# Spreads of the index matrices in three or four parts, later tiles' x loaded behind the first queries, ScalarE's early work spaced over tile 0

## The chip, the cores and the metric

The kernel runs on one core of one Trainium2 chip. TensorE (PE) multiplies matrices, VectorE (DVE), ScalarE (ACT) and GpSimd (POOL) work on rows of 128 partitions, and SyncE (SP) issues most of the transfers, which 16 DMA engines carry out. The metric is the device time of one execution in microseconds (us), as the median of several runs; a profile is one execution more.

## The reference, cut to what matters

```python
x = x + tanh(g_xattn) * xattn(layernorm(x), ctx)      # x: 1024 tokens x 256, ctx: 1024 keys x 256
x = x + tanh(g_ffn)   * ffn(layernorm(x))

def xattn(x, cond):                  # 16 heads of 16
    q = fq_sym(scale * (x @ Wq + bq)); k, v = fq_sym(cond @ Wkv + bkv)   # rounded to integers times a scale
    p = fq_unsigned(softmax(q @ k.T))                                    # 0..255 times a scale
    return (p @ v) @ Wp + bp

def ffn(x):                          # 688 hidden units; each weight is one of 16 table entries
    gate, up = x @ lut[gate_idx].T, x @ lut[up_idx].T
    return (silu(gate) * up) @ lut[down_idx].T
```

## The kernel before, in words

The 1024 tokens are 8 tiles of 128 rows (NT = 8). A unit u is one head of one tile: u = 16 t + h, 128 units in all. PE makes the scores of a unit against all 1024 keys (`scores`, L1000), DVE takes the row minimum of the negated scores (`max_unit`, L812), ACT takes exp and rounds to 16 bits (`exp_unit`, L627), SP transposes the probabilities of two units by one DMA (`transpose_probs`, L333), and PE multiplies them with v six units later (`times_v`, L1026). Score banks are two until unit 34 (TRIPLE), then three. Pair p of units writes one of three buffers, so exp of unit 2p waits until the transposition of pair p - 3 has landed (L622). After unit 34 there are six.

Each engine runs a written-out list: a head (projections of keys, values and of tile 0's queries), then for u in 0..127 its main step and `beside(u)`, the smaller steps hung on that unit.

Weights are decoded beside units 0 to 33. ACT casts the three index matrices to 16 bits (`indices_to_16_bits`, L572), SP stores them to DRAM (`keep_indices`, L346), and reads them back so that every group of partitions holds copies (`spread_indices`, L356): matrix 0 and 2 into `spread[0]`, matrix 1 into `spread[1]`. A spread is issued in two parts by columns, c = 0 and 1, each of three DMAs (rows 0 to 15 to 64 partitions, rows 0 to 7 and 8 to 15 to 32 partitions each). There are 30 pieces: 9 of the gate matrix, 9 of up, 12 of down. At unit u DVE marks piece u - 1 (`mark_places`, L803), at u = i + 2 PE decodes piece i, and at u = i + 3 ACT copies it (`store_parts`, L636) and POOL adds it up into wg, wu or wd (`add_parts`, L475, L477).

SP's queue is in order. Its list in the head: keep(0), spread (0,0), four transpositions of keys (L313), the transposition of tile 0's queries (L325), loads of the index matrices 1 and 2 (L369), spread (0,1), two transpositions of v (L318). In the loop a transposition of a pair follows each odd unit, and behind it, by the unit,

```python
KEEPS = {1: 1, 4: 2}
SPREADS = {3: (1, 0), 7: (1, 1), 11: (2, 0), 17: (2, 1)}
```

and then the transposition of the next tile's queries, 8 units after they are projected: at u = 10 for tile 1, u = 20 for tile 2. `scores` of unit 16 waits for tile 1's queries, and PE issues it while it works on unit 15.

The x of tiles 1 to 7 is loaded by ACT's queue in the head (L568). DVE takes LayerNorm statistics of these seven tiles in the head (`guess_rstd`, L709 to L717), POOL inverts the deviation (`invert_std`, 14 instructions), and ACT normalises, PE transposes and ACT stores them in groups of two tiles beside units 0 to 4 (`norm_x`, `transpose_xn`, `store_xnT`). Tile 1's queries are projected at unit 2 (L964, L966). DVE's `guess_rstd2` and POOL's `newton` (9 steps; DVE's `invert_std2` for the last tile) do the second LayerNorm; at unit 34 PE's first `gate_up` waits for all 30 pieces (L1106).

## Time and profile before

| | us |
|---|---|
| median of 3 runs | 301.27 (300.85 to 302.54) |
| the profiled execution, its own time | 303.22 |
| its span, first to last instruction | 301.1 |
| busy: PE, DVE, ACT, POOL | 244.7, 242.7, 206.7, 157.1 |

The profile shows one execution. The page gives busy times, and the trace gives instructions in order of time; "idle before <-" behind an instruction tells how long its engine waited and what released it. A DMA row of SP shows how long SP was held by issuing it, not when it landed.

### The profile page before, as it was taken

What the parts mean: (1) busy time and instruction counts of PE and PEld (TensorE: products, weight loads), DVE (VectorE), ACT (ScalarE), POOL (GpSimd) and SP (SyncE); (2) the same over time, 40 slices, a digit from 0 to 9 for tenths busy, and PEclk for the clock granted to TensorE, in tenths of its full rate; (3) what the DMA queues carried; (4) which work ended last, traced back from release to release, by engine and by line L of the source; (5) the groups of instructions that cost most, each with busy time, mean ns of one, the idle gap of its engine ahead of it and who ended that gap; (6) DMA issues with size and microseconds to landing.
All of it is one profiled execution on the core that took longest, in us unless ns stands there. A gap on an engine that the chain in (4) does not pass through costs nothing. (4 is left out here: it accounts for less than half of the span.)

```text
span 301.1 us, 7209 instructions
## 1 busy us (share of the span) xinstructions
PE 244.7 (81%) x2672; PEld 170.8 (57%) x2672; DVE 242.7 (81%) x496; ACT 206.7 (69%) x386; POOL 157.1 (52%) x308
## 2 busy tenths in 40 slices
PE   6998038666956739679999999899999999998976
PEld 5753015443634426447657667566756666676965
DVE  3598983999999959858899899799899899873342
ACT  0354059766766657767979979969988989965222
POOL 1458260586378423595367458438448533544320
PEclk9999555855565557659999999999999999999799
DMA  7659998999999999586999999999999999988001
GB/s 264 198 204 206 207 346 204 269 195 227 226 223 172 225 199 168 110 167 151 168 180 242 187 214 179 194 215 193 229 204 179 224 216 195 177 191 158 2 0 35
DMA packets 166550, 56.79 MB, mean 189 GB/s; under 512 B 161522, under 2 KB 164724, under 8 KB 165748
## 3 DMA queue, kind: packets, MB, share of 16 engines
q1 hardware_dynamic: 163936, 54.24, 90.6%
q10 hardware_dynamic: 2580, 2.10, 2.1%
q8 instruction: 21, 0.34, 0.5%
q14 instruction: 13, 0.11, 0.1%
HBM read 13.85 MB, written 2.11 MB: 53 GB/s over the span
## 5 line engine op out<-in xcount | busy, mean ns | idle before, releaser
L812 DVE TENSOR_SCALAR_CACHE_REDUCE ctxT_sb<-S 128x1024 f16<-128x1024 f32 x128 | 152.7, 1218 | 23.3 <-PE S L1000 23.0
L627 ACT ACTIVATE work<-S,ebias 128x1024 uint16<-128x1024 f32 x80 | 88.8, 1113 | 41.2 <-DVE ctxT_sb L812 34.4
L1000 PE MATMUL S<-keysT,qT 64*128 64x512 f16 x256 | 56.3, 439 | 29.5 <-ACT work L627 17.7
L627 ACT ACTIVATE spread<-S,ebias 128x1024 uint16<-128x1024 f32 x48 | 53.1, 1112 | 4.6 <-DVE ctxT_sb L812 4.0
L1000 PEld LDWEIGHTS S<-keysT,qT 64*128 64x128 f16 x256 | 12.4, 95 | 48.9 <-ACT work L627 23.4
L501 POOL TENSOR_TENSOR vT<-vT 128x256 f32<-128x256 f32 x21 | 15.3, 729 | 42.7 <-ACT vT L661 42.7
L803 DVE TENSOR_SCALAR marks<-spread,group_sb 128x1280 bf16<-128x1280 bf16 (+3 forms) x60 | 35.1, 626 | 2.9 <-PE S L1089 2.8
L475 POOL TENSOR_TENSOR parts<-parts 128x160 f32<-128x160 f32 (+3 forms) x30 | 15.5, 516 | 32.2 <-ACT parts L636 26.7
L1058 PE MATMUL B<-yT,wg 128*128 128x128 f32 x144 | 26.2, 307 | 2.5 <-issue 1.8
L1089 PE MATMUL S<-pickers,marks 128*128 128x48 bf16 (+1 forms) x536 | 24.0, 205 | 0.5 <-DVE marks L803 0.4
L1058 PEld LDWEIGHTS B<-yT,wg 128*128 128x128 f32 x144 | 19.6, 197 | 7.2 <-issue 3.6
L1089 PEld LDWEIGHTS S<-pickers,marks 128*128 128x128 bf16 (+1 forms) x536 | 21.3, 111 | 4.0 <-DVE marks L803 2.0
L1058 PE MATMUL B<-yT,wu 128*128 128x128 f32 x144 | 22.7, 281 | 0.0
L1026 PEld LDWEIGHTS A<-vint,spread 128*128 128x128 f16 x384 | 13.2, 96 | 12.2 <-issue 11.9
L1058 PEld LDWEIGHTS B<-yT,wu 128*128 128x128 f32 x144 | 19.8, 199 | 0.0
L1026 PE MATMUL A<-vint,spread 128*128 128x16 f16 x384 | 16.7, 170 | 3.0 <-ACT oT L643 2.3
L1070 PE MATMUL B<-wd,vT 128*128 128x256 f32 x72 | 18.5, 393 | 0.0
L486 POOL TENSOR_SCALAR nt<-rs,var 128x1 f32<-128x1 f32 x21 | 7.2, 343 | 19.3 <-DVE rs L839 17.8
L505 POOL TENSOR_TENSOR vT<-vT 128x256 f32<-128x256 f32 x21 | 15.3, 727 | 1.7
L627 ACT ACTIVATION_READ_ACCUMULATOR work<-S,ebias 128x1 f32 x80 | 15.8, 197 | 0.0
L636 ACT COPY parts<-S 128x480 f32<-128x480 f32 (+3 forms) x30 | 15.3, 508 | 0.0
L1026 PE MATMUL A<-vint,work 128*128 128x16 f16 x224 | 10.0, 172 | 6.5 <-ACT oT L643 5.0
(158 smaller groups left out, 452.3 us busy)
## 6 DMA issues: line engine op xcount, KB each, us to landing
spread<-idx_dram SPq DMA_DIRECT2D x2, 736.0 KB
spread<-idx_dram SPq DMA_DIRECT2D x4, 368.0 KB
spread<-idx_dram SPq DMA_DIRECT2D x2, 688.0 KB
spread<-idx_dram SPq DMA_DIRECT2D x4, 344.0 KB
spread<-idx_dram SPq DMA_DIRECT2D x2, 640.0 KB
spread<-idx_dram SPq DMA_DIRECT2D x4, 320.0 KB
idx_dram<-idx SPq DMA_DIRECT2D x3, 344.0 KB, 7.5
ctxT_sb<-ctxT SPq DMA_DIRECT2D x2, 512.0 KB, 3.9
```

The lines of the kernel that those rows point to most:

```text
L475: pool.tensor_tensor(part(0), part(0), part(1), ALU.add).then_inc(s["sum_step"], 1)
L501: pool.tensor_tensor(gu[:, 1, :], gu[:, 0, :], gu[:, 1, :], ALU.mult).then_inc(s["gated_ready"], 1)
L505: pool.tensor_tensor(h, h, gu[:, 1, :], ALU.mult).then_inc(s["h_ready"], 1)
L627: nc.scalar.activation(probs[pair_buffer(p)][:, j, :], score_buffer(u)[:, :], ACT.Exp, bias=ebias[u % 3][:, :], scale=-1.0, accum_out=psum ...
L636: nc.scalar.copy(parts[i % 2][0:rows, :, 0:cols], decode_bank(i)[0:rows, 0:3 * PARTS].rearrange("p (e c) -> p e c", e=3)[:, :, 0:cols]).th ...
L803: last = nc.vector.tensor_scalar(target, source, group_sb[:, v:v + 1], None, ALU.is_equal)
L812: nc.vector.tensor_scalar(junk[:, u % 2, :], score_buffer(u)[:, :], math.log(PMAX), None, ALU.add, ALU.min, accum_out=ebias[u % 3][:, :]). ...
L1000: last = nc.tensor.matmul(score_buffer(u)[:, c * HALF:(c + 1) * HALF], qT[t % 2][c * R:(c + 1) * R, h, :], keysT[c * R:(c + 1) * R, h, :], ...
L1026: last = nc.tensor.matmul(O[:, h * D:(h + 1) * D], probsT[pair_buffer(p)][:, j, i, :].bitcast(fp16), vint[:, i, h * D:(h + 1) * D], start= ...
L1058: last = nc.tensor.matmul(bank[:, half + j * P:half + (j + 1) * P], w[:, k, c * P:(c + 1) * P], yT[:, k, :], start=(k == 0), stop=(k == CC ...
L1070: last = nc.tensor.matmul(down_bank(p), h[:, c * P:(c + 1) * P], wd[:, c, :], start=(c == 0), stop=(c == FCH - 1))
L1089: last = nc.tensor.matmul(target, hot[i % HOTS][v][:, first:first + rows], pickers[:, v, :, :], start=(v == 0), stop=(v == VP - 1))
```

## The change

- Spreads are cut by `CHUNKS` into 3, 4 and 4 parts instead of 2, 2 and 2, and `SPREADS` places those of matrices 1 and 2 behind units 3, 5, 7, 9 and 12, 15, 18, 21. Those of matrix 0: the first at its old place but half the size, the second ahead of the index loads, the third behind the transpositions of v.
- x of tiles 1 to 7 moves from ACT's queue to SP's, behind tile 0's queries.
- Their statistics move from the head into units 0 (tiles 1, 2) and 3 (tiles 3 to 7); POOL's inversions to unit 1 and, in three steps, units 4 to 6.
- ACT's normalising and storing moves from units 0 to 4 to units 3 to 17 (`X_UNITS`), its casts from units 0 and 1 to 1 and 5. Tile 1's queries are projected at unit 4 instead of 2, so their transposition stands at u = 12 on SP, behind spread (2,0).
- A Newton step of the second LayerNorm takes 2 instructions instead of 3, with one instruction more (`half2`) on DVE ahead of it.
- PE's first `gate_up` waits for the 18 gate and up pieces; the down pieces are waited for at unit 46. POOL clears the padding of each matrix by itself.

```diff
+    CHUNKS = ((0, 2 * PG * C, 5 * PG * C, IC),
+              (0, 2 * PG * C, 4 * PG * C, 6 * PG * C, IC),
+              (0, IC // 4, IC // 2, 3 * IC // 4, IC))
+    SPREADS = {3: (1, 0), 5: (1, 1), 7: (1, 2), 9: (1, 3), 12: (2, 0), 15: (2, 1), 18: (2, 2), 21: (2, 3)}
...
+        X_UNITS = {4: 1, 9: 2, 13: 3, 17: 4}
+        TO_16_BITS = {1: 1, 5: 2}
+
+        LATER = ((1, 3), (3, NT))
...
-            return 2 if n == 1 else (n - 2) * H + 12
+            return 4 if n == 1 else (n - 2) * H + 12
...
-        KEEPS = {1: 1, 4: 2}
-        SPREADS = {3: (1, 0), 7: (1, 1), 11: (2, 0), 17: (2, 1)}
-        HEAD_COLS = (4 * PG * C, 4 * PG * C, IC // 2)
+        KEEPS = {2: 1, 7: 2}
...
             transpose_q(0)
+            sp.dma_start(x_sb[:, 1:NT, :], x.rearrange("(t p) c -> p t c", p=P)[:, 1:NT, :]).then_inc(s["in_x"], 16)
+            spread_indices(0, 1)
             for m in range(1, MATS):
                 sp.dma_start(idx_sb[m], idx[m, :, :]).then_inc(in_idx[m], 16)
-            spread_indices(0, 1)
             for m in V_ORDER:
                 transpose_v(m)
+            spread_indices(0, 2)
...
+                if u == 1:
+                    clear_weights(0)
+                    invert_std(1, *LATER[0], range(3))
+                if u == 2:
+                    clear_weights(1)
+                if u == 6:
+                    clear_weights(2)
                 if 0 <= u - DEC < NP:
                     add_parts(u - DEC)
+                if 4 <= u < 7:
+                    invert_std(2, *LATER[1], [u - 4])
...
-                    pool.tensor_scalar(nt1[:, :], a[:, :], a[:, 0:1], var2[:, 0:1], ALU.mult, ALU.mult).then_inc(s["newton_step"], 1)
-                    pool.wait_ge(s["newton_step"], n + 3 * i + 1)
-                    pool.tensor_scalar(nt2[:, :], nt1[:, :], -0.5, 1.5, ALU.mult, ALU.add).then_inc(s["newton_step"], 1)
-                    pool.wait_ge(s["newton_step"], n + 3 * i + 2)
-                    pool.tensor_scalar(b[:, :], a[:, :], nt2[:, 0:1], 1.0, ALU.mult, ALU.mult).then_inc(s["newton_step"], 1)
+                    pool.tensor_scalar(nt1[:, :], a[:, :], a[:, 0:1], half2[:, 0:1], ALU.mult, ALU.mult).then_inc(s["newton_step"], 1)
+                    pool.wait_ge(s["newton_step"], n + 2 * i + 1)
+                    pool.tensor_scalar(b[:, :], nt1[:, :], 1.5, a[:, 0:1], ALU.add, ALU.mult).then_inc(s["newton_step"], 1)
...
+                if u in X_UNITS:
+                    store_xnT(X_UNITS[u])
+                if u + 1 in X_UNITS:
+                    act.wait_ge(s["shift_ready"], 2 if X_UNITS[u + 1] == 1 else 3)
+                    norm_x(range(*x_group(X_UNITS[u + 1])))
+                if u in TO_16_BITS:
+                    indices_to_16_bits(TO_16_BITS[u])
...
+                if u == 0:
+                    dve.wait_ge(s["in_x"], 16)
+                    guess_rstd(1, 4, *LATER[0])
+                if u == 3:
+                    guess_rstd(2, 10, *LATER[1])
                 i = u - DEC + HOTS
...
-            dve.wait_ge(s["in_x"], 16)
-            guess_rstd(1, 4, 1, NT)
             largest_v(0)
...
-                                pe.wait_ge(s["weights_stored"], NP)
+                                pe.wait_ge(s["weights_stored"], len([q for q in PIECES if q[0] < 2]))
                                 pe.wait_ge(s["x1_ready"], 1)
...
+                        if t == 2:
+                            pe.wait_ge(s["weights_stored"], NP)
                     down(t - 2, range(*DOWN[h]))
```

## Rows read from the trace of the kernel before

**Rows 1.** Busy time by stretch: us, then engines, granted clock, DMA share, GB/s.

```profile
60.00:80.00 20.00, 13.92 (x209) 9.15 (x209) 19.43 (x31) 13.04 (x25) 13.85 (x24) 0.54 1.11 216
...
140.00:272.00 132.00, 125.20 (x1402) 87.91 (x1403) 119.72 (x240) 119.15 (x226) 73.29 (x143) 1.00 1.04 198
```

**Rows 2.** SP's issues in order of time, head: start, time SP is held.

```profile
19.12 2.06 SPq L356 DMA_DIRECT2D spread<-idx_dram  x3
21.23 13.86 SPq L313 DMA_TRANSPOSE keysT<-work  x4
...
31.72 3.37 SPq L313 DMA_TRANSPOSE keysT<-work  x1
35.13 1.57 SPq L325 DMA_TRANSPOSE qT<-qparts  x1
```

**Rows 3.** The same, decode stage.

```profile
55.22 2.06 SPq L356 DMA_DIRECT2D spread<-idx_dram  x3
...
57.81 6.75 SPq L333 DMA_TRANSPOSE zq_both<-work  x1
64.69 2.52 SPq L333 DMA_TRANSPOSE work<-work  x1
...
76.10 2.01 SPq L325 DMA_TRANSPOSE qT<-qparts  x1
```

**Rows 4.** Time from issue to landing: tile 0's queries, tile 1's, and pair 9.

```profile
DMA to landing us min/median/max: 3.7/3.7/3.7
DMA to landing us min/median/max: 4.2/4.2/4.2
DMA to landing us min/median/max: 9.8/9.8/9.8
```

**Rows 5.** DMA share and GB/s of single microseconds (columns as in rows 1).

```profile
41.00:42.00 1.00, 0.00 (x0) 0.00 (x0) 1.00 (x3) 1.00 (x2) 1.00 (x3) 0.50 1.03 407
...
57.00:58.00 1.00, 0.20 (x2) 0.10 (x2) 0.97 (x4) 1.00 (x3) 0.31 (x1) 1.00 0.53 205
...
67.00:68.00 1.00, 0.99 (x27) 0.86 (x24) 1.00 (x3) 0.47 (x1) 0.92 (x2) 0.50 1.14 217
```

**Rows 6.** DVE in the head, in order of time.

```profile
27.35 1.86 DVE L763 TENSOR_TENSOR work<-zq_both,work 128x512 f16<-128x512 f32 x2 [0.66 <-ACT work L590]
31.15 2.38 DVE L709 BATCH_NORM_STATS2 stats<-x_sb 128x6 f32<-128x256 f32 x7
...
34.53 2.34 DVE L778 TENSOR_REDUCE vmax<-vT 128x1 f32<-128x1024 f32 x2
```

**Rows 7.** Units 0, 6 and 16 on DVE, projection and unit 16's scores on PE.

```profile
39.67 1.23 DVE L812 TENSOR_SCALAR_CACHE_REDUCE ctxT_sb<-S 128x1024 f16<-128x1024 f32 x1 [0.89 <-PE S L1000]
...
48.78 2.06 PE L964 MATMUL A<-wq_sb,xnT 128*128 128x256 f32 x4
...
58.42 1.22 DVE L812 TENSOR_SCALAR_CACHE_REDUCE ctxT_sb<-S 128x1024 f16<-128x1024 f32 x1
...
81.73 0.57 PE L1000 MATMUL S<-keysT,qT 64*128 64x512 f16 x2
...
84.29 1.22 DVE L812 TENSOR_SCALAR_CACHE_REDUCE ctxT_sb<-S 128x1024 f16<-128x1024 f32 x1
```

**Rows 8.** The page's group of marks: busy, mean ns of one, idle before.

```profile
L803 DVE TENSOR_SCALAR marks<-spread,group_sb 128x1280 bf16<-128x1280 bf16 (+3 forms) x60 | 35.1, 626 | 2.9 <-PE S L1089 2.8
```

**Rows 9.** Units 24 to 26: ACT and DVE.

```profile
106.44 0.87 DVE L803 TENSOR_SCALAR marks<-spread,group_sb 128x1024 bf16<-128x1024 bf16 x2
...
108.06 1.11 ACT L627 ACTIVATE work<-S,ebias 128x1024 uint16<-128x1024 f32 x1 [4.09 <-DMA work<-work]
...
110.99 1.23 DVE L812 TENSOR_SCALAR_CACHE_REDUCE ctxT_sb<-S 128x1024 f16<-128x1024 f32 x1 [3.67 <-PE S L1000]
```

**Rows 10.** Unit 34 in order of time: PE's first gate_up.

```profile
132.28 1.19 PE L1058 MATMUL B<-yT,wg 128*128 128x128 f32 x4 [1.79 <-issue]
```

**Rows 11.** The chain that ended last: a Newton step's middle instruction.

```profile
285.81 0.17 DVE nt L849
```

More of the change, by code:

```diff
@@ L213, in gated_cross_attention_and_lut_ffn @@
         kept = [sem(f"kept{m}") for m in range(MATS)]
-        in_spread = [[sem(f"in_spread{m}_{c}") for c in range(2)] for m in range(MATS)]
+        in_spread = [[sem(f"in_spread{m}_{c}") for c in range(len(CHUNKS[m]) - 1)] for m in range(MATS)]
         idx_dram = nc.dram_tensor("idx_dram", [MATS, IR, IC], bf16, kind="Internal").ap()
@@ L400, in _, with invert_std @@
                                    pattern=[[-1, P]], channel_multiplier=1).then_inc(s["consts"], 1)
-            def invert_std(g, a, b):
+            def invert_std(g, a, b, steps):
                 n = 12 * g
-                pool.wait_ge(s["var_ready"], g + 1)
                 r, v, w = rstd1[:, a:b], var1[:, a:b], step1[:, a:b]
-                for i in range(3):
+                for i in steps:
                     if i:
                         pool.wait_ge(s["rstd_step"], n + 4 * i)
+                    else:
+                        pool.wait_ge(s["var_ready"], g + 1)
                     pool.tensor_tensor(w, r, r, ALU.mult).then_inc(s["rstd_step"], 1)
@@ L416, in invert_std @@
                     pool.tensor_tensor(r, r, w, ALU.mult).then_inc(s["rstd_step"], 1)
[L417 to L420 removed]
+                if 2 in steps:
+                    pool.wait_ge(s["rstd_step"], n + 12)
+                    pool.tensor_tensor(shift1[:, a:b], mv1[:, a:b, 0], r, ALU.mult).then_inc(s["rstd_ready"], 1)
+                    pool.wait_ge(s["rstd_ready"], g + 1)
+                    pool.tensor_scalar(shift1[:, a:b], shift1[:, a:b], -1.0, 0.0, ALU.mult, ALU.add).then_inc(s["shift_ready"], 1)
             def scale_keys(b):
@@ L521, in beside, with clear_weights @@
                     newton(t - 1)
-            def clear_weights():
-                pool.wait_ge(s["idx16_ready"], MATS)
-                pool.memset(wd[:, FCH - 1, :], 0.0).then_inc(s["cleared"], 1)
-                pool.memset(wg[:, :, F:], 0.0).then_inc(s["cleared"], 1)
-                pool.memset(wu[:, :, F:], 0.0).then_inc(s["cleared"], 1)
-            invert_std(0, 0, 1)
+            def clear_weights(m):
+                pool.wait_ge(s["idx16_ready"], m + 1)
+                rest = (wg[:, :, F:], wu[:, :, F:], wd[:, FCH - 1, :])[m]
+                pool.memset(rest, 0.0).then_inc(s["cleared"], 1)
+            invert_std(0, 0, 1, range(3))
             scale_keys(0)
@@ L788, in mark_places @@
                 m, at, n, rows = PIECES[i]
-                dve.wait_ge(in_spread[m][0], 16 * len(SPREAD_PARTS))
-                if at[1] * F >= HEAD_COLS[m] if m == 2 else (at + n) * C > HEAD_COLS[m]:
-                    dve.wait_ge(in_spread[m][1], 16 * len(SPREAD_PARTS))
+                end = (at + n) * C if m < 2 else (at[1] + n) * F
+                for c, first in enumerate(CHUNKS[m][:-1]):
+                    if first < end:
+                        dve.wait_ge(in_spread[m][c], 16 * len(SPREAD_PARTS))
                 if i >= HOTS:
@@ L836, in guess_rstd2 @@
                 else:
-                    chain(nc.vector.tensor_scalar(var2[:, :], mv2[:, 1:2], EPS, None, ALU.add), "ln_step", n + 3)
-                    chain(nc.vector.tensor_scalar(bits2[:, :], var2[:, :].bitcast(i32), 1, None, ALU.logical_shift_right), "ln_step", n + 4)
+                    nc.vector.tensor_scalar(var2[:, :], mv2[:, 1:2], EPS, None, ALU.add).then_inc(s["ln_step"], 1)
+                    nc.vector.tensor_scalar(half2[:, :], mv2[:, 1:2], -0.5, -0.5 * EPS, ALU.mult, ALU.add).then_inc(s["ln_step"], 1)
+                    dve.wait_ge(s["ln_step"], n + 3)
+                    chain(nc.vector.tensor_scalar(bits2[:, :], var2[:, :].bitcast(i32), 1, None, ALU.logical_shift_right), "ln_step", n + 5)
                     nc.vector.tensor_scalar(rs[0][:, :].bitcast(i32), bits2[:, :], -1.0, float(0x5F3759DF), ALU.mult,
@@ L844, in invert_std2 @@
                 dve.wait_ge(s["magic_ready"], p + 1)
-                n = 0
                 for i in range(3):
                     a, b = rs[i], rs[i + 1]
-                    chain(nc.vector.tensor_scalar(nt1[:, :], a[:, :], a[:, 0:1], var2[:, 0:1], ALU.mult, ALU.mult), "last_newton", n + 1)
-                    chain(nc.vector.tensor_scalar(nt2[:, :], nt1[:, :], -0.5, 1.5, ALU.mult, ALU.add), "last_newton", n + 2)
-                    chain(nc.vector.tensor_scalar(b[:, :], a[:, :], nt2[:, 0:1], None, ALU.mult), "last_newton", n + 3)
-                    n += 3
+                    chain(nc.vector.tensor_scalar(nt1[:, :], a[:, :], a[:, 0:1], half2[:, 0:1], ALU.mult, ALU.mult), "last_newton", 2 * i + 1)
+                    chain(nc.vector.tensor_scalar(b[:, :], nt1[:, :], 1.5, a[:, 0:1], ALU.add, ALU.mult), "last_newton", 2 * i + 2)
                 dve.wait_ge(s["yT_ready"], p)
@@ L863, in result @@
             def result(p):
+                if p == 0:
+                    dve.wait_ge(s["tg_ready"], 1)
                 dve.wait_ge(s["down_ready"], p + 1)
@@ L1130, in beside @@
                 if n is not None:
-                    pe.wait_ge(s["xnT_stored"], X_GROUPS if n > 1 else 2)
+                    pe.wait_ge(s["xnT_stored"], next(g for g in range(X_GROUPS) if n < x_group(g)[1]) + 1)
                     project_q(n)
```

46 lines of the change are left out of this document (15 added, 31 removed).

## The prediction

> **What bounds the kernel now.** I read the busy times by stretch first. From 140 to 272 us PE, DVE and ACT are all over 90% busy [rows 1]; the change touches nothing there. The decode stage, about 40 to 138 us, is different: from 60 to 80 us DVE is 97% busy, ACT 65%, and the DMA share is 1.11, which means that the DMA engines are occupied all the time [rows 1]. So I read SP's queue next. The reader should see that there one issue follows another: a transposition holds SP for 2.0 to 2.5 us when only another transposition is ahead, but 6.75 us when a spread is ahead [rows 3]. The stage thus has two bounds side by side: DVE, and the DMA queue with SP. Where the DMA queue wins, units wait: exp of unit 24 waits 4.09 us for pair 9's transposition, issued behind spread (2,1) and landed after 9.8 us [rows 4], and DVE then idles 3.67 us [rows 9]. The head ends with tile 0's queries, which land at 35.13 + 3.7 = 38.8 us [rows 2, 4]; DVE is ready at 38.8 as well, since it idles 0.89 us before unit 0 at 39.67 [rows 7].
>
> **Prices of the DMA queue.** From the landing of tile 0's queries (38.8) to the landing of tile 1's (76.10 + 4.2 = 80.3) [rows 3, 4] are 41.5 us with a full queue. In it go 8 transpositions (two of v, pairs 0 to 4, the queries), the two index loads of 688 KB, two stores of 344 KB, and spreads of 1472, 1280 and 1472 KB (columns times 128 partitions times 2 bytes), 4.12 MB. At 2.3 us a transposition (between 2.01 and 2.52 of rows 3) is 18.4; the loads at the 407 GB/s of rows 5 are 3.4; the stores at half of that rate 1.6 or so. That leaves 18.1 us, or 4.4 us per MB of spread. A check from both sides: the transposition behind the 1280 KB spread holds SP 6.75 instead of 2.3 us, so 4.5 us, or 6.5 with the issue of 2.06 before it [rows 3]: 3.6 to 5.2 us per MB.
>
> **The change, part by part.**
>
> *The head.* The fourth transposition of keys waits for DVE's split at 27.35 + 1.86 = 29.2 [rows 6]. Before, the queue was behind: 19.12 plus a spread of 1280 KB, then five transpositions [rows 2]. Now that spread is half as large and the x load no longer runs beside the store ahead of it, so I let the fourth go at 29.3. By the time until the next issue, 35.13 - 31.72 = 3.4 us [rows 2], and the queries' 3.7 to land it is 36.4; at 2.3 us for the fourth 35.3. I take 35.9, 2.9 us earlier; if the queue is still late, at least 1.4 us (half of a 1280 KB spread at the lower price is 2.2, of which some is spent on waiting for DVE). DVE drops 3.4 us of statistics (31.15 to 34.53, seven tiles) [rows 6] and is ready at 38.8 - 3.4 = 35.4. So unit 0 starts at 36.65.
>
> *Units 0 to 8.* DVE now has to take the statistics in units 0 and 3. The x load is issued at about 34 behind the queries and needs 2.2 us at 407 GB/s [rows 5] plus some 1 us beyond the queries' landing: 39.1. DVE waits 1.2 us after unit 0. From scores at 35.9 to unit 6: 0.75 to the start, six row minima at 1.2 [rows 7], five pieces of two marks at 0.626 [rows 8], the wait of 1.2, and the statistics: at 0.34 a tile [rows 6], with the small instructions behind them, 1.4 and 2.7. That is 19.5. One wait comes on top: tile 1's projection is now in unit 4, where PE waits for ACT's store of the normalised x and then needs 2.9 us at half clock (2.06 for the first part) [rows 7] before it issues unit 6's scores, 2.2 us late by my chain. Unit 6 then starts at 57.6, against 58.42 [rows 7]. The query scale (three small instructions of DVE, about 1 us) lies before unit 6 in the old order and behind it in the new, so by unit 8 both stand level. What spacing ACT out and the shorter head give, the statistics and the x wait take. I price it at 0; from both sides, -2 (projection wait hidden) to +2 (x lands 2 us later).
>
> *Tile 1's queries.* This is the step on which the forecast hangs. Before, they landed at 80.3 and PE wanted them at 81.73 [rows 3, 4, 7]: 1.4 us to spare. Now their transposition stands two units later on SP, behind pair 5 and behind spread (2,0). Ahead of it, counted from 35.9: the x load 2.2, index loads 3.4, stores 1.6, nine transpositions 20.7, and spreads (0,1), (0,2), all of matrix 1 and (2,0), together 5.42 MB, 23.9. The sum is 51.8: it lands at 87.7. PE, and behind it every engine, stands until then. With nothing queued when pair 5 is ready at about 74, pair 5, the 688 KB spread and the queries would still take 2.3 + 3.0 + 2.3 + 2 to land = 83.6, so some 2 us late even in the best case of a free queue. At 87.7 unit 16's row minimum starts at 88.4 instead of 84.29 [rows 7].
>
> *To unit 26.* Piece 24 at unit 25 now needs spread (2,3), which stands behind pair 10. Behind the queries: pairs 6 to 10 and tile 2's queries, 13.8, and 2.02 MB of spread, 8.9. The same reckoning for before, from 80.3 to pair 9's landing at 108.0, gives 23.3 for a measured 27.7, since SP also waits for the engines; I add 2.9 of those 4.4. It lands at 113.3. The marks take 0.9, and unit 26 starts at 114.2 instead of 110.99: +3.2 us [rows 9]. The stall of unit 24 is gone, but a wait for indices has its place. DVE alone would be there sooner: from 84.29 to the marks' end at 107.3 it idled hardly [rows 7, 9], and 4.1 later is 111.4. So the queue decides here.
>
> *Unit 34.* PE waited until the last down piece was added and started gate_up at 132.28 after 1.79 us of idleness [rows 10]. With 18 pieces to wait for this goes; the shorter Newton chain on POOL (3 instructions less, each at least 0.2 us as on DVE [rows 11]) brings the second LayerNorm's rows 0.8 us earlier. I take 2.2 of the 2.6, with 1.5 and 2.7 as bounds. Everything later waits for this PE work, so it counts in full.
>
> *The tail.* Three instructions of 0.17 + 0.03 go from the last chain [rows 11], one of about 0.17 comes: -0.4 us. In the other tiles `newton` lies beside units and costs nothing either way; if POOL had no slack there it would be 0.8 us a tile.
>
> Sum: +3.2 - 2.2 - 0.4 = +0.6 us on the span of 301.1. The profiled execution took 303.22, 2.0 above the median, so I put the sum on the median: 301.9 us.
>
> The Trainium skill, page "DMA: Bandwidth & Descriptors", section "Bandwidth", says to batch DMAs to a MiB or more, and its fit has a fixed cost of about 2 us in each. The parts here shrink from 320 to 736 KB to 160 to 416 KB. By that rule five more spreads would cost up to 10 us, unless the cost hides behind other queued transfers.
>
> **Rivals.**
>
> *A. The queue keeps up: faster.* If a spread in parts slips in between transpositions (say under 3 us per MB), the queries land by 82 and nothing stands at units 16 and 25. The 3.67 us stall goes [rows 9] and the span loses 3.6 + 2.2 + 0.4 = 6.2: 295.1 us. For it: ACT's waits at units 18 and 24 are caused by the large spreads. Against it: SP is held without a gap behind each spread [rows 3], and bytes before the queries grow. It decides once the price falls below 3.3 us per MB.
>
> *B. Every extra spread costs its issue: slower.* Three more DMAs hold SP 2.06 us. Four more spreads stand ahead of tile 1's queries. Before, this was hidden: while spread (1,1) was issued the DMA share was 1.14, yet before spread (1,0), which waited for its store, it was 0.53 for a microsecond [rows 5]. Between 0 and 8.2 us, half is +4: 306 us. This is also the way in which the skill's rule would show.
>
> *C. The x load lands late*, as in the head before, where it ran beside others. Each us beyond 39.1 would be a us at unit 0, but the queue decides from unit 16 on, so it costs nothing at the end unless A holds. It ends within the forecast's range.
>
> **How the numbers follow.** The forecast (with C) has 0.50, A 0.28, B 0.22. The forecast's own range, from 3.9 to 5.0 us per MB and the bounds above, is 299 to 305: 0.15 faster, 0.45 same, 0.40 slower. A is faster, B slower. Together 0.355, 0.225 and 0.42. Half a per cent, 1.5 us, is about what a measurement of this kernel can tell. For 8 in 10 the range goes to A's time and a little beyond B's: 295.5 to 307.
>
> **What would show it.** Right: PE idle before unit 16's scores with the queries' DMA as releaser, DVE waiting for a spread at unit 25, no wait of exp for a transposition at units 18 and 24, gate_up at unit 34 without waiting for POOL, unit 0 near 36.7. Wrong: no wait for the queries (A), or SP issues with a low DMA share between them (B).

## The result and the profile after

| | before | after |
|---|---|---|
| median, same chip, 4 runs each | 301.9 (300.85 to 304.3) | 308.85 (307.03 to 309.32) |
| the profiled execution, its own time | 303.22 | 308.61 |
| its span | 301.1 | 306.9 |

The ratio is 1.021, 95% interval 1.013 to 1.028: slower by 2.1%, where the forecast was 301.9 us with a range of 295.5 to 307.0. The ratios, here and below, leave out the slow runs (those more than 1.5% above the fastest of their kernel), while the medians count all, so that the two need not agree.

To find the place, I compare the starts of the same units on DVE (the row minimum) in the two traces. The difference of a unit says how far the kernel after is ahead (-) or behind (+) there.

| unit | before | after | difference |
|---|---|---|---|
| 0 | 39.67 | 35.43 | -4.24 |
| 6 | 58.42 | 55.72 | -2.70 |
| 15 | 81.14 | 79.36 | -1.78 |
| 16 | 84.29 | 92.26 | +7.97 |
| 20 | 94.32 | 103.66 | +9.34 |
| 26 | 110.99 | 120.33 | +9.34 |
| 34 | 128.47 | 138.10 | +9.63 |
| 38 | 137.45 | 144.13 | +6.68 |
| 127 | 271.51 | 277.86 | +6.35 |
| end of span | 301.1 | 306.9 | +5.8 |

Between these two traces the loss arises at unit 16 and at unit 20. The busy times of one stretch of the kernel after (columns as in [rows 1]) show the first:

```profile
85.00:92.00 7.00, 0.39 (x2) 0.13 (x2) 0.00 (x0) 0.00 (x0) 0.00 (x0) 0.50 1.06 192
```

From 85 to 92 us DVE, ACT and POOL do nothing while the DMA share is 1.06: the DMA engines are occupied and everything else stands. From 145 to 278 us DVE, ACT and PE are over 90% busy, as they were before [rows 1].

How far can two single traces be compared? The last experiment below edits the kernel before only at unit 34, so that up to there it runs the same code (its profiled execution took 302.79 us, that of the kernel before 303.22). Its unit 16 started at 84.32, as before (84.29), but unit 20 at 99.16 instead of 94.32 and unit 26 at 114.19 instead of 110.99, since exp of unit 18 waited 7.61 us for a transposition and not 2.60:

```profile
97.24 1.11 ACT L627 ACTIVATE work<-S,ebias 128x1024 uint16<-128x1024 f32 x1 [7.61 <-DMA work<-work]
```

So a difference of up to 5 us at units 20 to 26 between two traces is no effect by itself; the medians must bear it out. The loss at unit 16 is clear of this: 92.26 against 84.29 and 84.32.

Now the DMA queue. First SP's issues of the kernel after in order of time (start, time SP is held); the counterpart is [rows 2, 3]:

```profile
29.85 2.59 SPq L334 DMA_TRANSPOSE qT<-qparts  x1
32.49 0.59 SPq L377 DMA_DIRECT2D x_sb<-x  x1
...
58.70 2.04 SPq L365 DMA_DIRECT2D spread<-idx_dram  x3
60.78 3.65 SPq L342 DMA_TRANSPOSE zq_both<-work  x1
...
82.98 2.04 SPq L365 DMA_DIRECT2D spread<-idx_dram  x3
85.07 4.30 SPq L334 DMA_TRANSPOSE qT<-qparts  x1
89.47 2.25 SPq L342 DMA_TRANSPOSE work<-work  x1
92.61 1.77 SPq L342 DMA_TRANSPOSE ctxT_sb<-work  x1
94.48 2.58 SPq L365 DMA_DIRECT2D spread<-idx_dram  x3
...
113.49 2.07 SPq L365 DMA_DIRECT2D spread<-idx_dram  x3
```

Tile 0's queries are issued at 29.85 instead of 35.13 [rows 2], tile 1's at 85.07 instead of 76.10 [rows 3], behind spread (2,0) of 82.98. From issue to landing they took, in this order,

```profile
DMA to landing us min/median/max: 4.9/4.9/4.9
DMA to landing us min/median/max: 6.4/6.4/6.4
```

so they landed at 34.75 and 91.47. PE waited for the second, and DVE behind it:

```profile
91.61 0.61 PE L1019 MATMUL S<-keysT,qT 64*128 64x512 f16 x2 [11.15 <-DMA qT<-qparts]
92.15 0.38 PE L1046 MATMUL A<-vint,ctxT_sb 128*128 128x16 f16 x8
```

```profile
92.26 1.22 DVE L828 TENSOR_SCALAR_CACHE_REDUCE ctxT_sb<-S 128x1024 f16<-128x1024 f32 x1 [9.70 <-PE S L1019]
102.47 1.27 DVE L819 TENSOR_SCALAR marks<-spread,group_sb 128x1024 bf16<-128x1024 bf16 x2 [2.20 <-issue]
119.54 0.88 DVE L819 TENSOR_SCALAR marks<-spread,group_sb 128x1024 bf16<-128x1024 bf16 x2 [3.94 <-DMA spread<-idx_dram]
```

There are three waits of DVE that belong to the change, not two. The first, 9.70 us at unit 16, and the third, 3.94 us for spread (2,3) ahead of unit 26, are those of the forecast. The one in the middle is not. The marks at 102.47 are the first of the down matrix to need spread (2,1), issued at 94.48. In SP's rows that spread stands behind pair 7's transposition, which began only at 92.61 although SP had finished pair 6 at 89.47 + 2.25 = 91.7. What lies between is on PE: the `times_v` that empties the buffer of pair 7's transposition stands behind unit 16's scores in PE's in-order list and ran at 92.15. I read the chain as: late queries, blocked scores, blocked `times_v`, blocked transposition, late spread, and a second wait. Its own share is small: SP waited 0.8 us for PE there. The spread was late above all because it stood behind unit 15 in SP's list, and the list of pieces makes this worse: pieces 18 to 23 each read columns of the whole first half of the down matrix (JG = 8 of 16 blocks), so the marks of piece 18 wait for (2,0) and (2,1) together. Cutting that half in two could not let its first reader start sooner, and it put the second quarter four units behind the place of the whole half before. The 4.09 us of exp at unit 24 for a transposition [rows 9] is gone.

In unit 34 PE's first `gate_up` starts without a wait before it (1.79 us in [rows 10]):

```profile
139.79 1.22 PE L1078 MATMUL B<-yT,wg 128*128 128x128 f32 x4
```

In the Newton chain at the end a step has two instructions where three stood [rows 11]: 0.28 us (L865) at 291.91 and 0.23 us (L866) at 292.22.

### The profile page after: what moved, and what is told of

Same layout as the page of the kernel before. It is cut to its first block and busy times, and to the rows that moved or that the text cites. A ratio compares the mean times of both kernels' runs of the same rounds, so it can differ in the third digit from the quotient of the medians.

```text
span 306.9 us, 7271 instructions
## 1 busy us (share of the span) xinstructions
PE 244.0 (80%) x2672; PEld 171.3 (56%) x2672; DVE 240.4 (78%) x504; ACT 206.8 (67%) x386; POOL 156.7 (51%) x301
## 5 line engine op out<-in xcount | busy, mean ns | idle before, releaser
L819 DVE TENSOR_SCALAR marks<-spread,group_sb 128x1280 bf16<-128x1280 bf16 (+3 forms) x60 | 32.4, 581 | 8.2 <-DMA spread<-idx_dram 3.9
L1109 PE MATMUL S<-pickers,marks 128*128 128x48 bf16 (+1 forms) x536 | 25.6, 210 | 3.3 <-DVE marks L819 3.3
L1109 PEld LDWEIGHTS S<-pickers,marks 128*128 128x128 bf16 (+1 forms) x536 | 22.8, 115 | 7.9 <-DVE marks L819 4.0
L498 POOL TENSOR_SCALAR nt<-rs,half 128x1 f32<-128x1 f32 x21 | 7.2, 342 | 19.2 <-DVE rs L857 17.8
L1046 PEld LDWEIGHTS A<-vint,ctxT_sb 128*128 128x128 f16 x224 | 7.9, 100 | 10.5 <-issue 8.8
```

The lines of the kernel that those rows point to most:

```text
L819: last = nc.vector.tensor_scalar(target, source, group_sb[:, v:v + 1], None, ALU.is_equal)
L1046: last = nc.tensor.matmul(O[:, h * D:(h + 1) * D], probsT[pair_buffer(p)][:, j, i, :].bitcast(fp16), vint[:, i, h * D:(h + 1) * D], start= ...
L1109: last = nc.tensor.matmul(target, hot[i % HOTS][v][:, first:first + rows], pickers[:, v, :, :], start=(v == 0), stop=(v == VP - 1))
```

## The experiments

Each is named with its median, its ratio to the kernel before in runs of the same chip with the 95% interval, and the median of before there. "After" and "before" name the kernels that were edited. Starts of units are those of DVE in the profiled execution; the start of unit 0 differs by up to 3.8 us between kernels whose heads are the same, so small differences are read from the queries' or unit 0's time on, and those of units 20 to 26 with the caution above.

### After, tile 1's queries ahead of spread (2,0) in unit 12

```diff
-                if u in SPREADS:
-                    spread_indices(*SPREADS[u])
                 n = queries_at(u - 8)
                 if n is not None:
                     transpose_q(n)
+                if u in SPREADS:
+                    spread_indices(*SPREADS[u])
```

> The changed kernel with one swap on SP: at u = 12 the transposition of tile 1's queries is issued ahead of spread (2,0), not behind it. Theory Q (the queries are late because of the bytes queued ahead of them on SP): the 688 KB spread cost 85.07 - 82.98 = 2.1 us of issue and made the next transposition hold SP 4.30 instead of some 2.3 us, so the queries land about 3.5 us sooner, DVE's wait before unit 16 falls from 9.7 to about 6.2 us, and the time falls by 3 to 4 us, to about 305.3. Theory S (splitting itself costs, at each spread's issue): the same swap takes one issue of 2.1 us from ahead of the queries, so 2 us. Theory D (DVE's statistics and waits in tile 0 cost the time): no change within 1 us.

Measured: 308.69 us, 1.016 (1.006 to 1.026; before 302.08), span 307.4. Unit 0 was 1.7 us later than in the kernel after, unit 16 started at 89.62 (-2.6) with an idle time of 4.67 us instead of 9.70. But unit 20 started at 102.25 and unit 26 at 120.10, 0.2 before the kernel after. The queries came sooner and nothing was won, where 3 to 4 us had been expected: what unit 16 gained was lost again ahead of units 20 and 26, whose marks waited 3.81 us for (2,1) and 5.10 for (2,3), instead of 2.20 and 3.94.

### After, the queries in unit 9, ahead of spread (1,3)

```diff
-                n = queries_at(u - 8)
+                n = 1 if u == 9 else queries_at(u - 8) if u > 12 else None
```

This is again moved ahead of the spread.

> The changed kernel with the transposition of tile 1's queries at u = 9 of SP's list, behind pair 4 and ahead of spread (1,3); nothing else moves. Theory Q: it is issued at about 76.4 and lands at about 81, scores of unit 16 wait under 2 us, unit 16 starts near 82.5 (before: 84.29, changed: 92.26). The later waits for indices remain (DVE at unit 20 or 25 for matrix 2), since the same bytes are ahead of spread (2,3); the time falls by 5 to 9 us, to 300 to 304. Theory S: the queries come early too, but the eleven issues still cost, so the time stays above the kernel before, at 304 or more. Theory D: above 306.

Measured: 305.25 us (10 runs), 1.008 (1.003 to 1.012; before 302.08), span 302.4. SP issued the queries at 75.72, and unit 16 started at 81.87 without a wait, 2.4 us before [rows 7]. Then DVE stood at the marks of piece 18:

```profile
99.01 0.88 DVE L819 TENSOR_SCALAR marks<-spread,group_sb 128x1024 bf16<-128x1024 bf16 x2 [6.85 <-issue]
```

Unit 20 started at 99.80, unit 26 at 117.54. So the queries in unit 9 are worth some 3.6 us of the median, and the rest of the loss stays. It lies ahead of unit 20 at spread (2,1), which SP issued at 93.35, 1.1 us before the kernel after, and ahead of unit 26 at (2,3), where the marks waited 4.99 us. Spread (2,1) is late for its own sake, not only through the blocked `times_v`.

### After, matrix 1 in two parts

```diff
-              (0, 2 * PG * C, 4 * PG * C, 6 * PG * C, IC),
+              (0, 4 * PG * C, IC),
-    SPREADS = {3: (1, 0), 5: (1, 1), 7: (1, 2), 9: (1, 3), 12: ...
+    SPREADS = {5: (1, 0), 9: (1, 1), 12: ...
```

> The changed kernel with matrix 1 spread in two parts behind u = 5 and 9 (1280 and 1472 KB) instead of four behind 3, 5, 7, 9: the same bytes ahead of tile 1's queries, six DMAs fewer, the first part one pair later. Theory S: each spread saved gives back 2.06 us of SP, so the queries land about 4 us sooner and the time falls by about 4. Theory Q (the price goes by bytes, about 5 us per MB, whatever the parts): the queries land within 1 us of 91.5, and the time stays within 1 us of the changed kernel's 308.9; exp may wait for a transposition once or twice for up to 2 us in units 6 to 14.

Measured: 307.0 us, 1.010 (1.000 to 1.021; before 302.08), span 303.0. The queries were issued at 83.92, unit 16 started at 90.26, 2.0 us sooner for two spreads fewer and the same bytes, and unit 26 at 117.92, 2.4 sooner. From the landing of tile 0's queries to that of tile 1's it took 54.6 instead of 56.7 us. By this pair of traces a spread more costs about 1.0 us of the queue, half of its 2.06 us of issue; but two traces of the same list differ by more than these 2.1 us (below), so it is not shown. The median lies between the two theories, 4 us less and no change.

### Before, the new parts and places alone

```diff
+    CHUNKS = ((0, 2 * PG * C, 5 * PG * C, IC),
+              (0, 2 * PG * C, 4 * PG * C, 6 * PG * C, IC),
+              (0, IC // 4, IC // 2, 3 * IC // 4, IC))
+    SPREADS = {3: (1, 0), 5: (1, 1), 7: (1, 2), 9: (1, 3), 12: (2, 0), 15: (2, 1), 18: (2, 2), 21: (2, 3)}
...
-        SPREADS = {3: (1, 0), 7: (1, 1), 11: (2, 0), 17: (2, 1)}
-        HEAD_COLS = (4 * PG * C, 4 * PG * C, IC // 2)
...
+            spread_indices(0, 2)
```

Spread (0,2) is issued behind the transpositions of v, and the queries stay at unit 10.

> The kernel before with the new parts and their places alone (3, 4, 4 parts); x, statistics, ScalarE's work and tile 1's queries (u = 10, ahead of spread (2,0)) as before. Theory Q: ahead of the queries stand the same bytes as before but 640 KB that moved from ahead of tile 0's queries to behind them; tile 0's start about 2 us sooner, tile 1's land within 1.5 us of before's 80.3, no long wait at unit 16; exp's waits at units 18 and 24 (2.6 and 4.1 us) shrink, and a wait for spread (2,3) at unit 25 comes instead: 300 to 303. Theory S: five more issues of 2.06 us make it 305 or more. A third view, that the parts alone do what they are for: 297 to 299.

Measured: 310.18 us, 1.019 (1.004 to 1.033; before 302.08), span 308.0. Unit 16 started at 85.03 with 2.73 us of idleness, and then both waits for spreads are there, the two rows of DVE:

```profile
99.10 0.88 DVE L807 TENSOR_SCALAR marks<-spread,group_sb 128x1024 bf16<-128x1024 bf16 x2 [6.07 <-issue]
...
118.15 0.88 DVE L807 TENSOR_SCALAR marks<-spread,group_sb 128x1024 bf16<-128x1024 bf16 x2 [6.31 <-DMA spread<-idx_dram]
```

Unit 20 started 5.6 and unit 26 8.0 us after those of the kernel before; against the other trace of the same code (99.16 and 114.19) it is 0.7 and 4.8. This one part makes the kernel slower by 8.1 us in the medians, 1.9% in the ratio: about the whole change's 2.1%, with intervals that overlap. The moved x load, the spaced ACT and the rest are not needed for the loss. Of the theories only the one with 305 us or more holds in its number, and it is the waits for two late parts, not eleven issues as such, that the trace shows.

### After with the two parts and their old places

```diff
-    CHUNKS = ((0, 2 * PG * C, 5 * PG * C, IC),
-              (0, 2 * PG * C, 4 * PG * C, 6 * PG * C, IC),
-              (0, IC // 4, IC // 2, 3 * IC // 4, IC))
-    SPREADS = {3: (1, 0), 5: (1, 1), 7: (1, 2), 9: (1, 3), 12: (2, 0), 15: (2, 1), 18: (2, 2), 21: (2, 3)}
+    CHUNKS = ((0, 4 * PG * C, IC),
+              (0, 4 * PG * C, IC),
+              (0, IC // 2, IC))
+    SPREADS = {3: (1, 0), 7: (1, 1), 11: (2, 0), 17: (2, 1)}
...
-            spread_indices(0, 2)
...
-                n = queries_at(u - 8)
+                n = 1 if u == 10 else queries_at(u - 8) if u > 12 else None
```

> The changed kernel with the spreads in two parts at the columns and places of the kernel before (behind u = 3, 7, 11, 17) and tile 1's queries at u = 10: every other edit of the change stays (x behind the queries, statistics in tile 0, ScalarE spaced out, the shorter Newton step, gate_up's wait for 18 pieces). Theory P: the early units keep their 2 to 4 us of lead, units 16 to 26 run as in the kernel before (a wait of 3 to 4 us at unit 26), unit 34 gives 2.2 to 3 us: 297 to 300. If the x move or the statistics had cost time, it would be 302 or more.

Measured: 299.27 us (297.53 to 300.29), 0.990 (0.984 to 0.997; before 302.33), span 297.0. This version is faster than the kernel before, as expected (297 to 300), and I call it the best version below; one other comes out level with it. Its spreads hold up the transposition behind them longer than the parts do, and exp waits for a transposition again; SP's rows, then ACT's:

```profile
67.16 2.03 SPq L365 DMA_DIRECT2D spread<-idx_dram  x3
69.28 6.68 SPq L342 DMA_TRANSPOSE ctxT_sb<-work  x1
```

```profile
94.39 1.11 ACT L642 ACTIVATE work<-S,ebias 128x1024 uint16<-128x1024 f32 x1 [6.48 <-DMA work<-work]
```

But unit 16 started at 82.42, unit 20 at 96.31 and unit 26 at 112.07. A wait of exp costs DVE 3.98 us at unit 20 and 2.74 at unit 26, less than the waits for late parts (6.85 above at unit 20).

Where does it gain on the kernel before? Its lead is 4.2 us at unit 0 and still 1.9 at unit 16, but at units 20, 26 and 34 it is 2.0, 1.1 and 1.3 us behind, so nothing of the early lead is left in these two traces. From unit 34 to unit 38 it gains 3.4 us, and behind unit 127 another 2.0. Of these last 2.0, 0.5 are the Newton chain and 1.5 are TensorE's clock. In the kernel before it fell to 0.50 (1.2 GHz) around 281 to 283 us, behind two microseconds in which PE was 0.58 and 0.28 busy, and a group of four `gate_up` matmuls of PE there took 1.06 us instead of 0.61. In this version it stayed at 1.00 (2.4 GHz) behind much the same idleness (0.36 and 0.33 busy). The fall is in the profiled executions of before and after alike, and in seven of the fourteen in all, so it is not an effect of an edit, but a span can be 1.5 us longer by it.

### After, queries in unit 9, and the down parts sooner

```diff
-    SPREADS = {..., 12: (2, 0), 15: (2, 1), 18: (2, 2), 21: (2, 3)}
+    SPREADS = {..., 11: (2, 0), 13: (2, 1), 17: (2, 2), 19: (2, 3)}
```

> The kernel with tile 1's queries at u = 9, and matrix 2's four parts behind u = 11, 13, 17 and 19 instead of 12, 15, 18 and 21. Theory P (what decides is where a part stands in SP's queue against the unit that marks it; DMA capacity is just enough): the wait before unit 20 (about 6 us with the queries at u = 9 alone: unit 20 at 99.80) falls to under 2 us, unit 26 starts by 113 instead of 117.54, and the time falls by 4 to 6 us from 305.3, to 299 to 301. Theory C (the DMA queue has no capacity left in units 2 to 26, so a part placed earlier only pushes the transpositions back): exp or scores wait for a transposition instead, unit 26 starts at 116 or later, and the time stays above 303.

Measured: 304.56 us, 1.008 (1.003 to 1.012; before 302.33), span 303.7. Unit 20 started at 98.37 and unit 26 at 113.25, 1.4 and 4.3 us before those of the kernel with the queries in unit 9 alone, although unit 0 was 1.75 later. The marks now wait 3.48 us ahead of unit 20 and 1.93 ahead of unit 26, but exp waits too:

```profile
87.76 1.11 ACT L643 ACTIVATE work<-S,ebias 128x1024 uint16<-128x1024 f32 x1 [3.89 <-DMA zq_both<-work]
...
116.60 1.11 ACT L643 ACTIVATE work<-S,ebias 128x1024 uint16<-128x1024 f32 x1 [4.09 <-DMA ctxT_sb<-work]
```

Only 0.7 us of the median was won, not 4 to 6. With parts, neither placing that was tried frees the queue; the earlier one moves the wait from the marks to exp, as the theory of a queue without capacity had it.

### Before, each spread as one DMA

Three DMAs of a spread become one of 16 rows to 128 partitions, which puts the 8 copies of a row on neighbouring partitions.

```diff
-        SPREAD_PARTS = ((slice(0, IR), slice(0, VG // 2), P // 4),
-                        (slice(0, IR // 2), slice(VG // 2, VG), 0),
-                        (slice(IR // 2, IR), slice(VG // 2, VG), 3 * P // 4))
+        SPREAD_PARTS = ((slice(0, IR), slice(0, VG), 0),)
```

> The kernel before with one edit of layout: a spread is one DMA of 16 rows to 128 partitions instead of three (64, 32 and 32 partitions); copies of a row lie on 8 neighbouring partitions, and the table of groups and the pickers follow. The same bytes. In the kernel before, behind each spread some microseconds pass at a DMA share of about 0.45. Theory I (the 32-partition DMAs use half of the engines, which then hold the queue up): the low-share stretch goes, a transposition behind a spread holds SP 4 to 5 us instead of 6.4 to 6.8, waits of exp at units 18 and 24 shrink from 2.6 and 4.1 us to near 0, and the time falls by 3 to 4 us, to 298 to 299. Theory W (the price is set by the bytes written): no change within 1 us but 1.4 us less of issue in each spread.

Measured: 308.57 us, 1.021 (1.015 to 1.026; before 302.33), span 306.7. The rows of SP:

```profile
57.62 0.59 SPq L354 DMA_DIRECT2D spread<-idx_dram  x1
...
58.88 8.27 SPq L331 DMA_TRANSPOSE zq_both<-work  x1
```

The issue fell from 2.06 to 0.59 us, and the transposition behind it is held for 8.27 instead of 6.75 us [rows 3]: from the spread's issue to the transposition's end 9.5 us here, 9.3 there. Over all four spreads of the loop it is 9.5, 10.1, 9.0 and 9.8 us against 9.3, 8.8, 8.7 and 8.4, so the single DMA is some 0.8 us slower each (0.6 against the other trace of the kernel before), and exp waited up to 7.95 us. So the time of a large spread is not in its issues: up to 1.5 us less of issue bought nothing. Both theories missed the 2%, as neither had the single DMA as the slower way; why it is, no run here tells.

### After with early places, each spread as one DMA

```diff
-    SPREADS = {..., 12: (2, 0), 15: (2, 1), 18: (2, 2), 21: (2, 3)}
+    SPREADS = {..., 11: (2, 0), 13: (2, 1), 17: (2, 2), 19: (2, 3)}
+        SPREAD_PARTS = ((slice(0, IR), slice(0, VG), 0),)
```

The queries are in unit 9, ahead of spread (1,3).

> The kernel with queries at u = 9 and the early places for matrix 2, with spreads of one DMA each to 128 partitions. Theory I: each of the eleven spreads costs about 2 us of queue instead of 3.3 and holds SP 0.7 us instead of 2.06; no unit waits for a part or for a transposition, units 0 to 34 are bound by VectorE: unit 26 near 106 to 108, and the time 293 to 297. Theory W: as the early places alone, within 1 us.

Measured: 305.66 us (8 runs), 1.006 (1.001 to 1.011; before 302.33), span 302.2. Unit 20 started at 98.18, unit 26 at 112.80, as with three DMAs (98.37 and 113.25), although unit 0 was 1.75 us sooner. Taking 22 issues of SP away won nothing.

### The best version, each spread in two halves back to back

The places are those of the version with two parts, but a spread is issued as two column halves in one go, six DMAs, so that the number doubles and the places stay.

```diff
-                cols = slice(CHUNKS[m][c], CHUNKS[m][c + 1])
-                for rows, groups, first in SPREAD_PARTS:
...
+                middle = (CHUNKS[m][c] + CHUNKS[m][c + 1]) // 2
+                for cols in (slice(CHUNKS[m][c], middle), slice(middle, CHUNKS[m][c + 1])):
+                    for rows, groups, first in SPREAD_PARTS:
...
-                        dve.wait_ge(in_spread[m][c], 16 * len(SPREAD_PARTS))
+                        dve.wait_ge(in_spread[m][c], 32 * len(SPREAD_PARTS))
```

> All edits but the parts (two parts at the places of the kernel before, 299.3 us), with each of the six spreads issued as two column halves one right behind the other: the same bytes, order and places, twice the DMAs. Theory I1 (what an extra spread costs is its issue by itself): six more issues of 2.06 us, of which some is hidden: the time rises by 4 to 10 us, the transposition behind a spread still holds SP 5 to 7 us. Theory I2 (the cost lies in going back and forth between a spread and a transposition, about 1 us each time, and in the places): no change within 1.5 us; the transposition behind the spread holds SP about 2 us less, since the DMA engines work during the second issue.

Measured: 301.63 us (10 runs), 0.996 (0.992 to 1.000; before 302.45), span 297.5. The transpositions behind the four spreads of the loop are held 4.5 to 4.9 us instead of 5.9 to 6.9, while the issue takes 4.1 instead of 2.05. Issue and hold together are 35.8 us for the four against 34.4, 0.4 more a spread. Units 20 and 26 started at 95.75 and 111.14, even a little sooner. The median is 2.4 us above the best version's, with intervals that overlap. This stays between the two theories, but in SP's rows a doubled number of DMAs at the same places is cheap.

### The best version, its last spread cut in two

```diff
-              (0, IC // 2, IC))
-    SPREADS = {3: (1, 0), 7: (1, 1), 11: (2, 0), 17: (2, 1)}
+              (0, IC // 2, 3 * IC // 4, IC))
+    SPREADS = {3: (1, 0), 7: (1, 1), 11: (2, 0), 17: (2, 1), 19: (2, 2)}
```

> All edits but the parts, and only the last spread (second half of matrix 2) cut in two, behind u = 17 and u = 19. Theory P (a part helps where the transposition behind it is waited for and its own indices are not yet due): pair 9 is issued behind 688 KB instead of 1376, exp of unit 24 waits 0 to 1 us instead of 4, the third part lands before unit 25 marks it; the time falls by 1.5 to 3 us, to 296.5 to 298. Theory C (no capacity left): unit 26 starts within 1 us of 112.07, and the time is within 1 us of 299.3.

Measured: 299.6 us (6 runs), 0.989 (0.983 to 0.994; before 302.45), span 296.5. It is level with the best version in the ratio (0.990 there). Unit 26 started at 107.62, 4.45 us sooner; but unit 20, which no edit touches, was already 2.42 sooner, so that at most 2.0 are the smaller spread. By unit 38 0.8 of the lead was left; exp waited 3.24 us for a transposition at 110.96. A local gain here, if it is one, was gone within a few units, and the time stayed within 1 us of the best version's.

### The best version, matrices 0 and 1 in parts again

```diff
-    CHUNKS = ((0, 4 * PG * C, IC),
-              (0, 4 * PG * C, IC),
+    CHUNKS = ((0, 2 * PG * C, 5 * PG * C, IC),
+              (0, 2 * PG * C, 4 * PG * C, 6 * PG * C, IC),
...
-    SPREADS = {3: (1, 0), 7: (1, 1), 11: (2, 0), 17: (2, 1)}
+    SPREADS = {3: (1, 0), 5: (1, 1), 7: (1, 2), 9: (1, 3), 11: (2, 0), 17: (2, 1)}
...
+            spread_indices(0, 2)
```

> All edits with tile 1's queries at u = 10, matrices 0 and 1 in the new 3 and 4 parts at their new places, matrix 2 in two parts at its old places (u = 11, 17). Theory P+ (bytes by their price, about 1 us more for each added spread, and places): five parts instead of four before... in numbers, three spreads more, so tile 1's queries land 3 us later than with two parts (they had 0.3 us to spare: unit 16 at 82.42), unit 16 starts at 84 to 86, unit 20 at 99 to 101, and the time rises by 2 to 4 us over 299.3. If only matrix 2's late places had cost time, it stays within 1 us of 299.3.

Measured: 304.33 us (10 runs), 1.006 (1.002 to 1.010; before 302.45). The profiled execution (span 305.2) had a head 3.5 us later than that of the kernel after, so I take the time from the landing of tile 0's queries to that of tile 1's: 50.0 us, against 46.8 in the best version and 44.7 in the one with its last spread cut, whose list is the same up to there. The 640 KB that moved to behind tile 0's queries are 3.2 us of it, by 5.1 us per MB. That leaves 0 or 2.1 us, by the one or the other trace, for three more spreads: 0 to 0.7 each. The median is 5.1 us above the best version's, more than the 2 to 4 expected.

### Before, the wait of gate_up for 18 pieces alone

```diff
-                                pe.wait_ge(s["weights_stored"], NP)
+                                pe.wait_ge(s["weights_stored"], len([q for q in PIECES if q[0] < 2]))
```

The other 12 pieces are waited for at the first `down`.

> The kernel before with one edit: PE's first gate_up waits for the 18 gate and up pieces, the down pieces are waited for at unit 46. In the kernel before, PE idled 1.79 us there and gate_up started at 132.28. Theory: gate_up starts at 130.5 or when the second LayerNorm's rows are stored, and the time falls by 1.3 to 2.0 us. Rival: PE then waits at once for the next thing (ScalarE's store of yT at 130.36, or the gate's bank), and the gain is under 0.7 us.

Measured: 301.38 us (10 runs), 0.995 (0.991 to 1.000; before 302.45). From unit 36 to unit 38 it took 5.10 us instead of 6.69: 1.6 gained in the trace, 1.1 in the median, between theory and rival.

## Why the prediction was wrong

**The path is the one predicted.** PE stood before unit 16 for the queries, DVE waited for spread (2,3) at unit 25, exp no longer waited at units 18 and 24, and `gate_up` no longer waited for POOL. The place of the loss and the likelier sign (slower, 0.42) were right. The sizes were not: +5.8 us of span instead of +0.6. The difference of 5.2 comes from the price of the queue, one missing wait and some small terms.

**The failed step: "Prices of the DMA queue".** The 4.4 us per MB of spread was too low. From landing to landing of the two tiles' queries I had 51.8 us and the trace has 91.47 - 34.75 = 56.7. With my other terms (27.9) the 5.42 MB of spreads cost 28.8, or 5.3 us per MB. The same reckoning for other kernels, with the same terms for all but the spreads:

| kernel | spreads, MB in between | landing to landing | us per MB |
|---|---|---|---|
| before | 3, 4.12 | 41.5 | 4.4 |
| before, wait of gate_up alone (same list) | 3, 4.12 | 44.3 | 5.1 |
| best version | 3, 4.12 | 46.8 | 5.1 |
| best version, last spread cut (same list) | 3, 4.12 | 44.7 | 4.6 |
| best version, matrices 0 and 1 in parts | 6, 4.75 | 50.0 | 5.1 |
| after, matrix 1 in two parts | 5, 5.42 | 54.6 | 4.9 |
| after | 7, 5.42 | 56.7 | 5.3 |

So one list of transfers took 2.1 to 2.8 us more in one execution than in another, and the trace that I took the price from was the cheapest of all. With 5.1 my sum gives 55.5, which lands at 91.4, where 91.47 was measured; but tile 0's queries landed 1.15 us before my time, so 1.2 us of the stretch remain, which the four added spreads may explain. The rows of SP in the trace of before would have told: behind the spreads of 1280 and 1472 KB the issue and the hold beyond 2.3 us are 13.1 us for 2.69 MB, 4.9 per MB. The check from both sides gave 3.6 without the issue and 5.2 with it; SP is held by both, so the upper one was the better.

Two slips of the working did not matter. Two stores of 344 KB at half of 407 GB/s are 3.5 us, not 1.6; with that the price is 3.9 and the sum 51.1, since the term stands on both sides. And in [rows 5] the microsecond at a share of 0.53 (57 to 58) lies behind the issue of spread (1,0) at 55.22, not before it, so it shows no gap ahead of that spread.

**Rival B** had a chance of 0.22 and a price of half an issue for each extra spread. How much one costs is not settled: 1.0 us by one pair of traces, 0 to 0.7 by another, 0.4 for a doubling of its DMAs, all within what two traces of one list differ by. Four more ahead of the queries are 0 to 4 us. Its mechanism, the issue, is spoken against: one DMA instead of three, up to 1.5 us less of issue a spread, won nothing in either kernel. The Trainium skill, page "DMA: Bandwidth & Descriptors", section "Anatomy of one DMA — SWDGE (gpsimd) path", fits a fixed cost of about 2 us to each DMA that GpSimd issues; here SP issues. An added spread has three DMAs, and the runs show 0 to 1.0 us for the three. That the rest hides behind queued transfers is my reading; no run shows it.

**The missing step: spread (2,1).** I followed the queries and (2,3) and took (2,1) for punctual. It is wanted at unit 19 and was issued at 94.48. In the kernel after it is late in part through a chain that I could have read in the code: SP's list is in order, PE's list is in order, and blocked scores block the `times_v` that frees pair 7's buffer. The kernel with queries in unit 9 shows that the chain is only the smaller part: without it (2,1) is issued 1.1 us sooner and DVE waits 6.85 us. Together with (2,3) this makes the second stretch: 28.0 us from the queries' landing to that of (2,3) at about 119.5, against 25.6 in my sum, +2.4.

**The head.** I counted the smaller first spread as a gain of the head. Tile 0's queries landed at 34.75 in the kernel after, and at 34.81 in the best version, whose first spread has all its 1280 KB. The cut bought nothing there, and the 640 KB it moved behind the queries cost 3.2 us of the first stretch. On the kernel before, the parts alone did bring these queries 2.8 us sooner (36.0).

**Unit 26.** The landing of tile 0's queries at 34.75 instead of 35.9 gives -1.15, the first stretch +4.9, the second +2.4: 6.15 together, and unit 26 started at 120.33 instead of 114.2. Unit 34 gave more than forecast, 9.63 - 6.68 = 2.95 instead of 2.2, and the tail 0.55 instead of 0.4; between units 26 and 34 the kernel lost another 0.3 and between 38 and 127 it gained 0.3. That takes the 6.1 back to 5.2. The kernel with the wait alone puts 1.6 of those 2.95 on the wait for 18 pieces; the rest was not measured by itself. All this is against the one trace of before. Against the other trace of its code the kernel after is 6.1 us behind at unit 26 and not 9.3, so the agreement of single terms to a few tenths is in part luck.

**The early units.** Unit 0 started 1.2 us before my time and the x landed at 32.49 + 5.6 = 38.1, 1.0 before mine, so C did not come. My level at unit 8 was wrong: the kernel after led by 2.7 us there and by 1.8 at unit 15. The queue swallowed that lead at unit 16, so it costs the forecast nothing. The best version lost its early lead by unit 20 too. That version is 3.1 us (1%) faster than before, and in its trace the gain comes behind unit 34.

**Rival A** (the queue keeps up) fell with the price: it needed less than 3.3 us per MB. Behind it stood the thought that smaller spreads slip in between transpositions. They do hold each one up less, 3.65 us instead of 6.75, but there are more of them, and the last of each matrix comes later.

What the parts cost in all: the kernel after less the version without them is 308.85 - 299.27 = 9.6 us, and the parts alone on the kernel before 8.1 in the medians (1.9% in the ratio). That the parts with their places cause the loss is thus shown from both sides. The 3.6 us that the queries in unit 9 won back are a part of it. The remaining 6 are shared by the bytes that moved behind tile 0's queries, the later places of (2,1) and (2,3) and the cost of more spreads; earlier places won back 0.7 and fewer DMAs nothing. How these share it is not settled.

## What to carry to other kernels

Where a queue is full, cutting its large transfers did not make room: it took the hold off each small one and gave it to the last ones, and what counts is when the last byte lands that the next step wants. Make a list of each part with its time of landing and its first reader, for all of them and not only for the one that looks late, and cut only where a reader can start on the first part. Take the price of a queue from more than one execution: here the same list took 2.8 us more in a second one, and that was most of the error. If a late transfer blocks one in-order engine, follow what that engine would have freed for the queue, since the first wait can so make a second. And test a change of many edits by its parts: here one edit cost 8 to 10 us of the median (2 to 3%) and the others together gave 3.

## What the runs showed of the hardware

- A transposition issued behind a spread holds SP longer the larger the spread is: 6.75 us behind 1280 KB [rows 3], 3.65 behind 640 KB, and 2.0 to 3.6 behind another transposition in the same stage of the kernel before.
- One DMA of 16 rows to 128 partitions was slower than three of 16, 8 and 8 rows with the same bytes: 9.0 to 10.1 us against 8.4 to 9.3 from its issue to the end of SP's hold behind it, though it takes 0.5 to 1.3 instead of 2.1 us to issue. The copies of a row lie on other partitions in it, so the number of DMAs is not the only difference.
- The same list of transfers took 41.5 us in one execution and 44.3 in another, and unit 20 started at 94.32 and 99.16.
- The head is not the same in each execution: with the same head code, unit 0 started between 35.2 and 39.0 us.
- Behind unit 127, TensorE's granted clock fell from 1.00 to 0.50 (1.2 GHz) for a short stretch in seven of fourteen profiled executions, which made that part 1.5 us longer (29.0 to 29.6 us with the fall, 27.3 to 28.0 without, where the shorter Newton chain is worth 0.5).
